# Row scales worked out four pairs at a time by refinement steps, and normalised tokens kept in memory between two stages

## The chip, the cores and the metric

The kernel runs on 1 core of one Trainium2 chip. The metric is the device time of one execution in microseconds (us). The kernel before took a median of 3192.24 us over 3 runs (3188.02 to 3192.92).

## The reference, cut to what matters

Input x has 384 x 384 positions (tokens) of 128 channels, in fp32. One metaformer layer is computed:

```
act = (x - mean) / sqrt(var + 1e-6)                    # over the channels
n = layer_norm(act, 1e-5) * ln_g + ln_b
left, right = (n@Wl+bl) * sigmoid(n@Wgl+bgl), (n@Wr+br) * sigmoid(n@Wgr+bgr)   # masked
out[i,j,c] = sum_k left[i,k,c] * right[j,k,c]
x1 = x + ((layer_norm(out) * cg + cb) @ Wo + bo) * sigmoid(n@Wg+bg)
t = layer_norm(x1)                                     # as rows of 384 tokens
logits = t @ gate_w.T + gate_b;  softmax over each row's tokens;  top 8 per expert
pooled tokens -> 64 experts of two layers (gelu) -> added to the chosen tokens of x1
```

What the change touches are the two normalisations of the finishing stage (of `out` and of `x1`: one over the root of a variance for each token) and the normalised tokens n, which both the projections and the gate need.

## The kernel before, in words

Five parts run one after the other: `prepare` (weights), `project`, `multiply`, `finish_rows`, `experts`. Within a part each engine runs its own program, written out by hand, and the programs meet at semaphores. The helper `steps` unrolls a body of steps into a hardware loop; in step `pair` an engine works on `pair + LEAD` for the work that it does ahead, and on `pair - LAG` for the rest.

`project` goes over 384 rows of 384 tokens. SyncE (SP) loads x in pairs of rows, VectorE (DVE) takes statistics, GpSimd (POOL) works out scale and shift for a pair of rows (`norm_scale`) and keeps them in `x_scale` and `x_shift`, ScalarE (ACT) normalises into `xn`, TensorE (PE) transposes and projects, DVE multiplies value and gate into `stage`. SP stores `stage` by blocks of 16 rows, in six pieces during the next block; the first piece waits until the block is gated (L353).

`multiply` forms the product over k, channel by channel, and stores it in `product_scratch`.

`finish_rows` goes over 192 pairs of rows. For a pair, in this order of data:

1. SP loads the product (`prodT`) and x (L745, L747), `LOAD` steps ahead.
2. ACT normalises x again with `x_scale` and `x_shift` (L875); PE transposes it (L811), ACT copies it, PE multiplies by the gate's weights (L826), ACT takes the tanh.
3. PE transposes the product (L819) and DVE takes its statistics (L947, "product records"); PE multiplies the product by Wo (L833).
4. POOL works out the scales of one pair's product and of another pair's x1 at once, 128x12 values (`half_scale`, L291 to L303): subtract, add, square, scale, add, and a power of -0.5 (L302). Where one operation needs the one before it, a `drain` stands between them.
5. DVE scales the result and adds a bias (L958, "bias"), applies the gate (L966, "apply"); POOL adds x (L780, "residual"), which gives `x1`; SP stores it.
6. DVE takes the statistics of x1 (L941, "x1 records"); after its scales are known, DVE divides the first row of the pair and POOL the second (L733, `x1n`).
7. PE transposes x1n (L841, "tokens1"), ACT copies it, PE forms the logits (L848), ACT copies them. After every four pairs DVE finds the 8 largest (L975) and their places (L984) and copies both (L979, L986); ACT takes the exponentials (L910).

The order inside a step matters. PE, for each of the two rows: gate, tokens, product, tokens1; the logits after the first row; at the end of the step the two outward products (L852 to L862). DVE: bias, apply, x1 records, x1n, product records, and in some steps the search (L988 to L1006). POOL: residual of both rows, x1n, scales (L792 to L801).

Of the kernel before, what the change touches and what calls it, by code (L numbers as in the profile page):

```python
# [75 lines left out]
def steps(eng, step, count, body, lead, first=1):  # L76
# [7 lines left out]
    for n in range((whole - 1) * body, (whole + 1) * body):  # L84
        step(Step(n // body, n % body, body, count))


def mk_metaformer(nc, x, mask, ln_g, ln_b, Wl, bl, Wr, br, Wgl, bgl, Wgr, bgr, cg, cb, Wo, bo, Wg, bg,
# [3 lines left out]
    prod_d = nc.dram_tensor("product_scratch", [C, N, N], F32).ap()  # L92

# [15 lines left out]
    with ExitStack() as keep:  # L109
# [7 lines left out]
        x_scale = sb("x_scale", [P, N, T])  # L117
        x_shift = sb("x_shift", [P, N, T])
        with ExitStack() as early:
# [7 lines left out]
            project(nc, tensors, x_rows, sides_d, ident, w_hi, w_lo, mask_T, x_scale, x_shift)  # L127
# [6 lines left out]
        finish_rows(nc, tensors, x_rows, out_rows, prod_d, ident, wg_c, wo_c, bo_bc, gate_wT, gate_b2,  # L134
                    x_scale, x_shift, cand_v, cand_i, exp_sum, w1_a, weight1)
        experts(nc, tensors, out_tokens, ident, x_scale, x_shift, cand_v, cand_i, exp_sum, w1_a, weight1,
# [154 lines left out]
def half_scale(pool, st, s, minus_half, done):  # L291
# [12 lines left out]


def project(nc, tensors, x_rows, sides_d, ident, w_hi, w_lo, mask_T, x_scale, x_shift):
# [4 lines left out]
    with ExitStack() as stack:  # L311
# [5 lines left out]
        xn = sb("xn", [P, U // 2, T, C])  # L317
# [10 lines left out]
        xn_done = sem("p1_xn")  # L328
        xn_pool = sem("p1_xn_pool")
# [10 lines left out]
        def _(sp):  # L340
# [31 lines left out]
            for b in range(NB - 2, NB):  # L372
                block_of_rows(b, b % 2)
            for piece in range(2 * T):
                store(NB - 1, (NB - 1) % 2, piece)
            for buf in range(2):
# [52 lines left out]
        def _(pool):  # L429
            pool.wait_ge(half_set, 1)  # L430

            def scales(row):
# [5 lines left out]
                after(pool, xT_done, row.number(2 - U // 2))  # L438
# [8 lines left out]
                pool.tensor_scalar(xn[:, (k + 1) % (U // 2), T - 1, :], xin[:, k + 1, (T - 1) * C:T * C],  # L447
                                   s[:, 3, at:at + 1], s[:, 5, at:at + 1], ALU.mult, ALU.add).then_inc(xn_pool, 1)
                pool.tensor_copy(x_scale[:, bass.ds(row.number(), 2), :], s[:, 3].rearrange("p (r t) -> p r t", t=T))
                pool.tensor_copy(x_shift[:, bass.ds(row.number(), 2), :], s[:, 5].rearrange("p (r t) -> p r t", t=T))  # L450
# [8 lines left out]
        def _(pe):  # L459
            def transposes(row):  # L460
# [5 lines left out]
                for t in range(T):  # L466
                    last = pe.transpose(ps_x[k % 2][:, t * P:(t + 1) * P], xn[:, k % (U // 2), t, :], ident[:])
# [26 lines left out]
        def _(act):  # L494
            def normalise(row):
                k = row.k
                act.wait_ge(scale_done, row.group(2, 1))
                after(act, xT_done, row.number(1 - U // 2))
                s = small[:, k // 2]
                for t in range(T - k % 2):  # L500
                    at = k % 2 * T + t
                    last = act.activation(xn[:, k % (U // 2), t, :], xin[:, k, t * C:(t + 1) * C], ACT.Identity,  # L502
# [159 lines left out]
def finish_rows(nc, tensors, x_rows, out_rows, prod_d, ident, wg_c, wo_c, bo_bc, gate_wT, gate_b2,  # L662
                x_scale, x_shift, cand_v, cand_i, exp_sum, w1_a, weight1):
# [5 lines left out]
    LOAD, NORM, TURN, WEIGH = 6, 3, 2, 1  # L669
    ADD, RECORD, NORM1, TURN1, LOGITS, SEARCH, PLACES, EXPS = 1, 2, 4, 5, 6, 7, 8, 8  # L670
# [3 lines left out]
    with ExitStack() as stack:  # L674
# [3 lines left out]
        xn = sb("xn3", [P, 2, 2, T, C])  # L678
# [4 lines left out]
        st = sb("st3", [P, 2, 2, 2, T, 6])  # L683
        small = sb("small3", [P, 4, 5, 4 * T])
        minus_half = sb("minus_half3", [P, 4 * T])
# [6 lines left out]
        exps = sb("exps", [P, GT])  # L692
# [8 lines left out]
        half_set = sem("p3_half")  # L701
# [3 lines left out]
        xn_done = sem("p3_xn")  # L705
# [3 lines left out]
        x1n_pool = sem("p3_x1n_pool")  # L709
# [20 lines left out]
        def over_std(eng, pair, h):  # L730

            s = small[:, (pair.k + RECORD) % 4]
            return eng.tensor_tensor(x1n[:, pair.k % 2, h], x1[:, pair.k, h].rearrange("p (t c) -> p t c", c=C),  # L733
                                     s[:, 3, (2 + h) * T:(3 + h) * T].rearrange("p (n o) -> p n o", o=1)
                                     .broadcast_to([P, T, C]), ALU.mult)

        @block.sync
        def _(sp):
# [16 lines left out]

            def step(pair):
                if (pair + LOAD).exists():
# [13 lines left out]
        def _(pool):  # L771
            pool.memset(minus_half[:], -0.5).then_inc(half_set, 1)  # L772
            pool.wait_ge(half_set, 1)

            def residual(pair, h):
                k = pair.k
                pool.wait_ge(gated, pair.number(h + 1, 2))
                if h == 0:
                    after(pool, stored[k], pair.group(U) * 16)
                pool.tensor_tensor(x1[:, k, h, :], branch[:, k % 2, h, :], xin[:, k, h, :],  # L780
                                   ALU.add).then_inc(x1_done, 1)

            def scales(pair):

                if (pair + TURN).exists():
                    pool.wait_ge(o_stats, pair.number(2 + 2 * TURN, 2))
                if (pair - RECORD).exists():
                    pool.wait_ge(x1_stats, pair.number(2 - 2 * RECORD, 2))
                half_scale(pool, st[:, pair.k % 2].rearrange("p a h t s -> p (a h t) s"), small[:, pair.k % 4],
                           minus_half, scales_done)  # L790

            def step(pair):  # L792
# [3 lines left out]
                if (pair - NORM1).exists():  # L796

                    after(pool, x1T_done, (pair - NORM1).number(-2, 2))
                    over_std(pool, pair - NORM1, 1).then_inc(x1n_pool, 1)
                if (pair + TURN).exists() or (pair - RECORD).exists():  # L800
                    scales(pair)  # L801

            steps(pool, step, HALF, U, TURN, first=2)

        @block.tensor
        def _(pe):
            def tokens(pair, h):
                pe.wait_ge(xn_done, pair.number(h + 1, 2))
                after(pe, xcp_done, pair.number(h, 2))
                for t in range(T):  # L810
                    last = pe.transpose(ps_x[:, t * P:(t + 1) * P], xn[:, pair.k % 2, h, t, :], ident[:])  # L811
# [25 lines left out]
            def tokens1(pair, h):  # L837
                pe.wait_ge((x1n_done, x1n_pool)[h], pair.number(1))
# [25 lines left out]
            steps(pe, step, HALF, U, TURN, first=2)  # L864

        @block.scalar
        def _(act):
            def normalise(pair, h):

                if h == 0:  # L870
                    act.wait_ge(loaded[pair.k], pair.group(U, 1) * 32)
                after(act, xT_done, pair.number(h - 3, 2))
                row = pair.number(h, 2)
                for t in range(T):
                    last = act.activation(xn[:, pair.k % 2, h, t, :], xin[:, pair.k, h, t * C:(t + 1) * C],  # L875
                                          ACT.Identity, bias=x_shift[:, bass.ds(row, 1), t],
                                          scale=x_scale[:, bass.ds(row, 1), t])
                last.then_inc(xn_done, 1)

# [15 lines left out]
            def expert_logits(pair):  # L895

                unit, slot = pair.k % GROUP, pair.k // GROUP
# [5 lines left out]
                act.activation(logits[:, slot, unit * N:(unit + 1) * N], ps_l[:],  # L903
                               ACT.Identity, bias=gate_b2[:]).then_inc(log_done, 1)

            def exponentials(pair):

                g, slot = pair.group(GROUP), pair.k // GROUP
                act.wait_ge(neg_done, pair.group(GROUP, 1))
                act.activation(exps[:], logits[:, slot, :], ACT.Exp, bias=neg_max[:, slot:slot + 1],  # L910
                               accum_out=exp_sum[:, bass.ds(g, 1)]).then_inc(exp_done, 1)

            def step(pair):
                turn, weigh, back = pair + TURN, pair + WEIGH, pair - TURN1
                for h in range(2):
                    for stage, at in ((gate, weigh), (tokens, turn), (normalise, pair + NORM), (tokens1, back)):
# [8 lines left out]
            steps(act, step, HALF, U, NORM, first=2)  # L925

        @block.vector
        def _(dve):
# [4 lines left out]
            def x1_normalise(pair):  # L933
                dve.wait_ge(scales_done, pair.number(1 + RECORD + TURN))
                after(dve, x1T_done, pair.number(-3, 2))
                over_std(dve, pair, 0).then_inc(x1n_done, 1)

            def x1_records(pair, h):
                dve.wait_ge(x1_done, pair.number(h + 1, 2))
                for t in range(T):  # L940
                    last = dve.bn_stats(st[:, (pair.k + RECORD) % 2, 1, h, t, :], x1[:, pair.k, h, t * C:(t + 1) * C])  # L941
                last.then_inc(x1_stats, 1)

            def product_records(pair, h):
                dve.wait_ge(oT_done, pair.number(h + 1, 2))
                for t in range(T):
                    last = dve.bn_stats(st[:, pair.k % 2, 0, h, t, :], ps_o[h][:, t * C:(t + 1) * C])  # L947
                last.then_inc(o_stats, 1)

            def bias(pair, h):  # L950
                s = small[:, (pair.k - TURN) % 4]
                dve.wait_ge(y_done, pair.number(h + 1, 2))
                if h == 0:
                    dve.wait_ge(scales_done, pair.number(1))
                y = ps_y[h]
                for t in range(T):
                    at = h * T + t
                    last = dve.scalar_tensor_tensor(y[:, t * C:(t + 1) * C], y[:, t * C:(t + 1) * C],  # L958
                                                    s[:, 3, at:at + 1], bo_bc[:], ALU.mult, ALU.add)
# [9 lines left out]
            def largest(pair):  # L969

                g, slot = pair.group(GROUP), pair.k // GROUP
                dve.wait_ge(log_done, pair.number(1))
                after(dve, exp_done, pair.group(GROUP, -1))
                dve.memset(neg_max[:, slot:slot + 1], 0.0)
                dve.max(top_v[:, slot, :], logits[:, slot, :]).then_inc(top_found, 1)  # L975
# [366 lines left out]
```

## Time and profile before

| | us |
|---|---|
| median of 3 runs | 3192.24 |
| profiled execution, its own time | 3186.64 |
| its span, first to last instruction | 3184.9 |
| PE busy | 2801.6 (88%) |
| DVE busy | 2652.3 (83%) |
| ACT busy | 2346.1 (74%) |
| POOL busy | 1974.4 (62%) |

The shares are averages over stages with different limits: the projections end at about 1085 us, the multiplication at about 1700 us, `finish_rows` at about 3074 us. A busy time counts an instruction's own span, so a drain or a wait is idle time. The granted clock of PE is 0.968 of full speed over the span. An idle time with the word "issue" is one in which the engine waited for nothing that the profile shows.

### The profile page before, as it was taken

What the parts mean: (1) busy time and instruction counts of PE and PEld (TensorE: products, weight loads), DVE (VectorE), ACT (ScalarE), POOL (GpSimd) and SP (SyncE); (2) the same over time, 40 slices, a digit from 0 to 9 for tenths busy, and PEclk for the clock granted to TensorE, in tenths of its full rate; (3) what the DMA queues carried; (4) which work ended last, traced back from release to release, by engine and by line L of the source; (5) the groups of instructions that cost most, each with busy time, mean ns of one, the idle gap of its engine ahead of it and who ended that gap; (6) DMA issues with size and microseconds to landing.
All of it is one profiled execution on the core that took longest, in us unless ns stands there. A gap on an engine that the chain in (4) does not pass through costs nothing. (4 is left out here: it accounts for less than half of the span.)

```text
span 3184.9 us, 78032 instructions
## 1 busy us (share of the span) xinstructions
PE 2801.6 (88%) x17591; PEld 2312.9 (73%) x17591; DVE 2652.3 (83%) x7714; ACT 2346.1 (74%) x5479; POOL 1974.4 (62%) x4474
## 2 busy tenths in 40 slices
PE   6999999999997599999998888888888888888835
PEld 4777777777775599999997676676767667676713
DVE  5899999999996477777776999999999999999952
ACT  5999999999996355555556888887888888888720
POOL 4777777777774000000004888888888888888860
PEclk8999999999998799999999999999999999999957
DMA  3888887777777899999988665555555556555436
GB/s 88 238 237 237 237 233 231 231 230 230 231 231 198 337 358 359 359 359 362 361 316 279 191 174 166 169 172 165 174 165 171 170 167 174 163 172 169 139 117 235
DMA packets 861519, 716.01 MB, mean 225 GB/s; under 512 B 19910, under 2 KB 807884, under 8 KB 849164
## 3 DMA queue, kind: packets, MB, share of 16 engines
q1 hardware_dynamic: 809740, 639.20, 65.0%
q10 hardware_dynamic: 51200, 75.51, 6.3%
q8 instruction: 28, 0.46, 0.1%
q0 software_dynamic: 512, 0.53, 0.1%
q14 instruction: 39, 0.32, 0.0%
HBM read 412.49 MB, written 302.25 MB: 224 GB/s over the span
## 5 line engine op out<-in xcount | busy, mean ns | idle before, releaser
L410 DVE SCALAR_TENSOR_TENSOR stage<-ps_w,mask_T,gates 128x256 f32 (+1 forms) x1152 | 496.0, 479 | 96.6 <-ACT gates L517 94.9
L587 ACT ACTIVATE hi<-raw 128x1152 fp32r (+1 forms) x256 | 304.7, 1241 | 287.4 <-PE ps_p L655 237.6
L479 PE MATMUL ps_w<-w_hi,xT_hi 128*128 128x512 f32 x1152 | 506.6, 440 | 3.0 <-DVE xT_lo L397 0.6
L619 DVE TENSOR_TENSOR lo<-raw,hi 128x1152 fp32r<-128x1152 f32 x256 | 336.3, 1355 | 202.1 <-ACT hi L587 147.5
L875 ACT ACTIVATE xn<-x,x_shift,x_scale 128x128 f32<-128x128 f32 x1152 | 482.4, 490 | 13.1 <-DMA x<-in_x_dram 13.1
L302 POOL TENSOR_TENSOR small<-small,minus_half 128x12 f32<-128x12 f32 x196 | 452.4, 2308 | 28.1 <-issue 0.4
L481 PE MATMUL ps_w<-w_hi,xT_lo 128*128 128x512 f32 x1152 | 455.3, 395 | 0.0
L480 PE MATMUL ps_w<-w_lo,xT_hi 128*128 128x512 f32 x1152 | 455.2, 395 | 0.0
L651 PE MATMUL ps_p<-hi 128*128 128x384 f32 x1152 | 391.7, 340 | 64.0 <-DVE lo L619 60.8
L517 ACT ACTIVATE gates<-ps_w 128x256 f32<-128x256 f32 x1152 | 392.7, 376 | 61.3 <-PE ps_w L481 56.5
L502 ACT ACTIVATE xn<-xin,small 128x128 f32<-128x128 f32 x960 | 410.9, 487 | 30.0 <-POOL small L444 19.9
L772 POOL MEMSET minus_half<- 128x12 f32 x1 | 0.1, 107 | 694.6 <-POOLq L537 694.6
L780 POOL TENSOR_TENSOR x<-branch,x 128x384 f32<-128x384 f32 x384 | 376.2, 1001 | 59.4 <-issue 59.4
L655 PE MATMUL ps_p<-hi,lo 128*128 128x384 f32 x1152 | 386.5, 335 | 0.0
L653 PE MATMUL ps_p<-lo,hi 128*128 128x384 f32 x1152 | 386.2, 335 | 0.0
L958 DVE SCALAR_TENSOR_TENSOR ps_y<-ps_y,small,bo_bc 128x128 f32<-128x128 f32 x1152 | 315.3, 347 | 68.8 <-POOL small L302 66.2
L826 PEld LDWEIGHTS ps_g<-wg_c,xnT 128*128 128x128 f32 x2304 | 287.7, 192 | 112.4 <-issue 112.4
L888 ACT ACTIVATE gates<-ps_g 128x384 f32<-128x384 f32 x384 | 188.1, 490 | 212.2 <-PE ps_g L826 206.6
L826 PE MATMUL ps_g<-wg_c,xnT 128*128 128x128 f32 x2304 | 339.9, 284 | 0.4 <-ACT gates L888 0.3
L841 PE MATMUL ps_t<-ident,x1n 128*128 128x128 f32 x1152 | 200.9, 284 | 155.3 <-POOL x1n L733 151.4
L833 PE MATMUL ps_y<-wo_c,prodT 128*128 128x128 f32 x2304 | 294.9, 278 | 34.3 <-DVE branch L966 34.2
L833 PEld LDWEIGHTS ps_y<-wo_c,prodT 128*128 128x128 f32 x2304 | 273.3, 192 | 45.5 <-DVE branch L966 45.5
(177 smaller groups left out, 6448.7 us busy)
## 6 DMA issues: line engine op xcount, KB each, us to landing
sides_scratch<-stage SPq DMA_DIRECT2D x144, 1024.0 KB, 6.7
raw<-sides_scratch SPq DMA_DIRECT2D x96, 1536.0 KB, 8.4
xin<-in_x_dram SPq DMA_DIRECT2D x192, 384.0 KB, 6.9
product_scratch<-prod ACTq DMA_DIRECT2D x128, 576.0 KB, 8.4
prodT<-product_scratch SPq DMA_DIRECT2D x192, 384.0 KB, 4.2
x<-in_x_dram SPq DMA_DIRECT2D x192, 384.0 KB, 4.8
out_dram<-x SPq DMA_DIRECT2D x192, 384.0 KB, 3.2
w_a<-in_L_ffn_weight_dram SPq DMA_DIRECT2D x8, 2048.0 KB, 13.2
```

What stands on the lines that cost most here:

```text
L302: pool.tensor_tensor(s[:, 3], s[:, 1], minus_half[:], ALU.pow).then_inc(done, 1)
L410: dve.scalar_tensor_tensor(stage[:, bass.ds(buf, 1), t, :, :, ii // 2, :, ii % 2].rearrange("p b s g c -> p (b s g) c"), ps_w[tile][:, 0:2 ...
L479: pe.matmul(dst[:], hi[:, at], w_hi[:], start=True, stop=False)
L480: pe.matmul(dst[:], hi[:, at], w_lo[:], start=False, stop=False)
L481: pe.matmul(dst[:], lo[:, at], w_hi[:], start=False, stop=True).then_inc(proj_done, 1)
L502: last = act.activation(xn[:, k % (U // 2), t, :], xin[:, k, t * C:(t + 1) * C], ACT.Identity, bias=s[:, 5, at:at + 1], scale=s[:, 3, at:a ...
L517: act.activation(gates[:, tile, :], ps_w[tile][:, 2 * C:4 * C], ACT.Sigmoid).then_inc(sig_done, 1)
L651: pe.matmul(ps[k * RT + r][:], hi[k][:, 0, t, at], hi[k][:, 1, t, :], start=(t == 0), stop=False)
L655: last = pe.matmul(ps[k * RT + r][:], lo[k][:, 0, t, at], hi[k][:, 1, t, :], start=False, stop=(t == T - 1))
L826: last = pe.matmul(ps_g[:, t * C:(t + 1) * C], xnT[pair.k % 2 * 2 + h][:, t * P:(t + 1) * P], wg_c[:], start=True, stop=True)
L833: last = pe.matmul(ps_y[h][:, t * C:(t + 1) * C], prodT[pair.k][:, h, t * P:(t + 1) * P], wo_c[:], start=True, stop=True)
L875: last = act.activation(xn[:, pair.k % 2, h, t, :], xin[:, pair.k, h, t * C:(t + 1) * C], ACT.Identity, bias=x_shift[:, bass.ds(row, 1), t ...
```

## The change

Four edits. (1) `half_scale` no longer takes a power; the new `inverse_root` finds one over the root by an integer first guess and two refinement steps, 11 instructions of POOL that each need the one before. It is called once in four steps (`BATCH`), on 128x48 values: the statistics of four pairs of products and of four pairs of x1. (2) `project` stores `xn` (16 rows of it now, not 8) to `normal_scratch`, and POOL no longer copies scale and shift; `finish_rows` loads the normalised tokens instead of working them out on ACT. (3) POOL divides both rows of x1 in one instruction; DVE no longer divides. (4) POOL copies the 8 largest and their places, not DVE; the exponentials write over the logits. Leads and lags grow with the batch. In `experts`, two tiles that shared memory with `x_scale` and `x_shift` get memory of their own.

```
+def inverse_root(pool, y, v, a, b):
+    def then():
+        pool.drain()
+    pool.tensor_scalar(y.bitcast(U32), v.bitcast(U32), -0.5, float(0x5F1FFFF9), ALU.mult, ALU.add)
+    then()
+    pool.tensor_tensor(a, y, y, ALU.mult)
+    then()
+    pool.tensor_tensor(a, a, v, ALU.mult)
+    then()
+    pool.tensor_scalar(a, a, -0.703952253, 0.703952253 * 2.38924456, ALU.mult, ALU.add)
+    then()
+    pool.tensor_tensor(y, y, a, ALU.mult)
...
+    pool.tensor_scalar(b, a, 0.375, -1.25, ALU.mult, ALU.add)
...
+    pool.tensor_scalar(b, b, 1.0, 1.875, ALU.mult, ALU.add)
+    then()
+    return pool.tensor_tensor(y, y, b, ALU.mult)
 def half_scale(...):
-    pool.tensor_tensor(s[:, 3], s[:, 1], minus_half[:], ALU.pow).then_inc(done, 1)
+    inverse_root(pool, s[:, 3], s[:, 1], s[:, 0], s[:, 2]).then_inc(done, 1)

 project, SP:
+            def keep_normal(pair, j):
+                sp.wait_ge(xT_done, pair * 2 + 2)
+                sp.dma_start(xn_d[bass.ds(pair, 1)].rearrange("n p r t c -> p (n r t c)"),
+                             xn[:, 2 * j:2 * j + 2].rearrange("p r t c -> p (r t c)")).then_inc(xn_kept[j], 16)
...     block_of_rows, after load and store of step j:
+                    if j > 0 or not isinstance(b, int) or b > 0:
+                        keep_normal(b * PAIRS + j - 1, (j - 1) % PAIRS)
 project, POOL:
-                pool.tensor_copy(x_scale[:, bass.ds(row.number(), 2), :], ...)
-                pool.tensor_copy(x_shift[:, bass.ds(row.number(), 2), :], ...)

 finish_rows:
-    LOAD, NORM, TURN, WEIGH = 6, 3, 2, 1
-    ADD, RECORD, NORM1, TURN1, LOGITS, SEARCH, PLACES, EXPS = 1, 2, 4, 5, 6, 7, 8, 8
+    LOAD, PRODUCT, TURN, WEIGH = 7, 5, 2, 1
+    ADD, RECORD, NORM1, TURN1, LOGITS, SEARCH, PLACES, EXPS = 1, 2, 7, 8, 9, 10, 11, 12
+    BATCH = 4
+    XN, LOAD_XN = 4, 5
 SP:
+            def load_normal(pair):
+                after(sp, xT_done, pair.number(2 - 2 * XN, 2))
+                sp.dma_start(xn[:, pair.k % XN]..., xn_d[bass.ds(pair.number(), 1)]...).then_inc(xn_in[pair.k % XN], 16)
 POOL:
+            def x1_normalise(pair):
+                seen = pair + RECORD
+                pool.wait_ge(scales_done, seen.group(BATCH, 3))
+                after(pool, x1T_done, pair.number(-2, 2))
+                pool.tensor_tensor(x1n[...both rows...], x1[:, pair.k]..., small[...]....broadcast_to([P, 2 * T, C]),
+                                   ALU.mult).then_inc(x1n_done, 1)
             def step(pair):
                 if (pair - ADD).exists():
                     for h in range(2):
                         residual(pair - ADD, h)
                 if (pair - NORM1).exists():
+                    x1_normalise(pair - NORM1)
+                ended = pair - EXPS
+                if ended.exists() and ended.k % GROUP == GROUP - 1:
+                    keep_found(ended)
+                if pair.k % BATCH == BATCH - 1 and (...):
                     scales(pair)
 PE, in a step, for h in 0, 1 (the logits after h = 0, outward after both):
-                    for stage, at in ((gate, weigh), (tokens, turn), (product, turn), (tokens1, back)):
+                    for stage, at in ((gate, weigh), (tokens, turn), (product, pair + PRODUCT), (tokens1, back)):
 PE, tokens1:
-                pe.wait_ge((x1n_done, x1n_pool)[h], pair.number(1))
+                if h == 0:
+                    pe.wait_ge(x1n_done, pair.number(1))
 ACT:
-            def normalise(pair, h): ...
 DVE, bias:
-                    dve.wait_ge(scales_done, pair.number(1))
+                    dve.wait_ge(scales_done, seen.group(BATCH, 3))      # seen = pair - PRODUCT
 DVE, step:
-                if (pair - NORM1).exists():
-                    x1_normalise(pair - NORM1)
-                        product_records(pair + TURN, h)
+                        product_records(pair + PRODUCT, h)
```

## Rows read from the trace of the kernel before

**Rows 1.** Busy time by stage: projections, multiplication, finishing (x: instructions; clock, DMA share, GB/s).
```profile
60.00:1080.00 1020.00, 963.26 (x4571) 739.77 (x4571) 870.79 (x2624) 880.75 (x2448) 726.74 (x2604) 0.97 0.79 231
...
1120.00:1650.00 530.00, 520.37 (x2912) 502.14 (x2911) 387.94 (x432) 300.39 (x323) 0.00 (x0) 1.00 0.97 362
...
1760.00:3050.00 1290.00, 1095.30 (x8408) 889.17 (x8405) 1207.89 (x4180) 1035.39 (x2459) 1139.00 (x1666) 0.99 0.57 165
```

**Rows 2.** Groups of POOL, 1850 to 2900 us: count | busy us, mean ns | idle before.
```profile
L302 POOL TENSOR_TENSOR small<-small,minus_half 128x12 f32<-128x12 f32 x150 | 346.3, 2308 | 21.3
L780 POOL TENSOR_TENSOR x<-branch,x 128x384 f32<-128x384 f32 x301 | 295.0, 1001 | 49.0 <-issue 49.0
...
L733 POOL TENSOR_TENSOR x1n<-x,small 128x384 f32<-128x384 f32 x151 | 124.9, 827 | 0.0
...
L300 POOL TENSOR_TENSOR small<-small 128x12 f32<-128x12 f32 x151 | 51.0, 338 | 22.2
L294 POOL TENSOR_TENSOR small<-st 128x12 f32<-128x12 f32 x151 | 33.6, 223 | 0.0
...
L297 POOL TENSOR_TENSOR small<-small 128x12 f32<-128x12 f32 x151 | 31.4, 208 | 21.5
```

**Rows 3.** Timeline of DVE, one step and the searches: start us, us, instructions.
```profile
2307.68 1.75 DVE L975 MAX8 top_v<-logits 128x8 f32<-128x1536 f32 x1
...
2309.47 0.15 DVE L977 TENSOR_SCALAR neg_max<-top_v 128x1 f32<-128x1 f32 x1
...
2310.27 1.64 DVE L958 SCALAR_TENSOR_TENSOR ps_y<-ps_y,small,bo_bc 128x128 f32<-128x128 f32 x6
2311.83 1.00 DVE L966 SCALAR_TENSOR_TENSOR branch<-gates,ps_y 128x384 f32<-128x384 f32 x2
2312.75 1.24 DVE L941 BATCH_NORM_STATS2 st<-x 128x6 f32<-128x128 f32 x6
2313.92 0.53 DVE L733 TENSOR_TENSOR x1n<-x,small 128x384 f32<-128x384 f32 x1
2314.38 1.27 DVE L947 BATCH_NORM_STATS2 st<-ps_o 128x6 f32<-128x128 f32 x6
2315.58 0.06 DVE L984 MATCH_VALUE_LOAD top_i<-top_v,logits 128x8 f32 x1
2315.64 1.74 DVE L984 FIND_INDEX8 top_i<-top_v,logits 128x8 uint32<-128x1536 f32 x1
```

**Rows 4.** Timeline of PE and POOL in one step of the finishing stage.
```profile
2301.31 0.49 PE L841 MATMUL ps_t<-ident,x1n 128*128 128x128 f32 x3
...
2303.62 0.49 PE L819 MATMUL ps_o<-ident,prodT 128*128 128x128 f32 x3
...
2304.20 0.82 POOL L733 TENSOR_TENSOR x1n<-x,small 128x384 f32<-128x384 f32 x1
...
2305.08 0.55 PE L841 MATMUL ps_t<-ident,x1n 128*128 128x128 f32 x3 [0.96 <-POOL x1n L733]
```

**Rows 5.** Groups of POOL over the whole span: operations on one tensor.
```profile
L447 POOL TENSOR_SCALAR xn<-xin,small 128x128 f32<-128x128 f32 x192 | 87.0, 453 | 37.0 <-issue 37.0
...
L298 POOL TENSOR_SCALAR small<-small 128x12 f32<-128x12 f32 x196 | 39.1, 199 | 13.3
...
L444 POOL TENSOR_SCALAR small<-small 128x6 f32<-128x6 f32 x192 | 38.1, 199 | 30.5 <-issue 30.5
```

**Rows 6.** Timeline of SP's queue over one block of the projections.
```profile
610.58 0.40 SPq L354 DMA_DIRECT2D sides_scratch<-stage  x1
...
632.53 6.26 SPq L344 DMA_DIRECT2D xin<-in_x_dram  x3
651.20 0.40 SPq L354 DMA_DIRECT2D sides_scratch<-stage  x1
```

**Rows 7.** Timeline: first bias, last bias and last exponentials of the finishing stage.
```profile
1712.53 1.65 DVE L958 SCALAR_TENSOR_TENSOR ps_y<-ps_y,small,bo_bc 128x128 f32<-128x128 f32 x6 [0.35 <-POOL small L302]
...
3034.12 1.65 DVE L958 SCALAR_TENSOR_TENSOR ps_y<-ps_y,small,bo_bc 128x128 f32<-128x128 f32 x6 [0.69 <-POOL small L302]
...
3071.51 1.57 ACT L910 ACTIVATE exps<-logits,neg_max 128x1536 f32<-128x1536 f32 x1 [2.02 <-DVE neg_max L977]
```

More of the change, by code:

```diff
@@ L73, in exists, with steps @@
         return not isinstance(self.q, int) or 0 <= self.number() < self.count
-def steps(eng, step, count, body, lead, first=1):
+def steps(eng, step, count, body, lead, first=1, more=0):
     for n in range(-lead, first * body):
@@ L83, in steps @@
             step(Step(q, k, body, count))
-    for n in range((whole - 1) * body, (whole + 1) * body):
+    for n in range((whole - 1) * body, (whole + 1) * body + more):
         step(Step(n // body, n % body, body, count))
@@ L328, in project @@
         xn_done = sem("p1_xn")
+        xn_kept = [sem(f"p1_xn_kept{n}") for n in range(U // 2)]
         xn_pool = sem("p1_xn_pool")
@@ L373, in _ @@
                 block_of_rows(b, b % 2)
+            keep_normal(N // 2 - 1, PAIRS - 1)
             for piece in range(2 * T):
                 store(NB - 1, (NB - 1) % 2, piece)
+            for j in range(PAIRS):
+                sp.wait_ge(xn_kept[j], 16 * NB)
             for buf in range(2):
@@ L497, in normalise @@
                 act.wait_ge(scale_done, row.group(2, 1))
-                after(act, xT_done, row.number(1 - U // 2))
+                after(act, xT_done, row.number(1 - U))
+                after(act, xn_kept[k // 2], row.q * 16)
                 s = small[:, k // 2]
@@ L728, in finish_rows, with slot, columns @@
         block = stack.enter_context(nc.Block())
[L730 to L735, printed above, removed]
+        def slot(step):
+            return step.k // BATCH % 2
+        def columns(step, kind, h):
+            at = ((kind * BATCH + step.k % BATCH) * 2 + h) * T
+            return slice(at, at + T)
         @block.sync
@@ L796, in step @@
                 if (pair - NORM1).exists():
-                    after(pool, x1T_done, (pair - NORM1).number(-2, 2))
-                    over_std(pool, pair - NORM1, 1).then_inc(x1n_pool, 1)
-                if (pair + TURN).exists() or (pair - RECORD).exists():
+                    x1_normalise(pair - NORM1)
+                ended = pair - EXPS
+                if ended.exists() and ended.k % GROUP == GROUP - 1:
+                    keep_found(ended)
+                if pair.k % BATCH == BATCH - 1 and ((pair + PRODUCT).exists() or (pair - (RECORD + BATCH - 1)).exists()):
                     scales(pair)
-            steps(pool, step, HALF, U, TURN, first=2)
+            steps(pool, step, HALF, U, PRODUCT, first=2, more=4)
         @block.tensor
@@ L854, in step @@
                 for h in range(2):
-                    for stage, at in ((gate, weigh), (tokens, turn), (product, turn), (tokens1, back)):
+                    for stage, at in ((gate, weigh), (tokens, turn), (product, pair + PRODUCT),
+                                      (tokens1, back)):
                         if at.exists():
@@ L862, in step @@
                         outward(weigh, h)
-            steps(pe, step, HALF, U, TURN, first=2)
+            steps(pe, step, HALF, U, PRODUCT, first=2, more=4)
         @block.scalar
         def _(act):
[L868 to L878, printed above, removed]
             def tokens(pair, h):
@@ L895, in expert_logits @@
             def expert_logits(pair):
-                unit, slot = pair.k % GROUP, pair.k // GROUP
+                unit, place = pair.k % GROUP, pair.k // GROUP
                 act.wait_ge(l_done, pair.number(1))
@@ L915, in step @@
                 for h in range(2):
-                    for stage, at in ((gate, weigh), (tokens, turn), (normalise, pair + NORM), (tokens1, back)):
+                    for stage, at in ((gate, weigh), (tokens, turn), (tokens1, back)):
                         if at.exists():
@@ L923, in step @@
                     exponentials(ended)
-            steps(act, step, HALF, U, NORM, first=2)
+            steps(act, step, HALF, U, TURN, first=2, more=4)
         @block.vector
@@ L1006, in step, with experts @@
                     places(ended)
-            steps(dve, step, HALF, U, TURN, first=2)
-def experts(nc, tensors, out_tokens, ident, x_scale, x_shift, cand_v, cand_i, exp_sum, w1_a, weight1,
+            steps(dve, step, HALF, U, PRODUCT, first=2, more=4)
+def experts(nc, tensors, out_tokens, ident, cand_v, cand_i, exp_sum, w1_a, weight1,
             weight2):
```

143 lines of the change are left out of this document (81 added, 62 removed).

## The prediction

> **What bounds the kernel now.** Read the busy times by stage first [rows 1]. The change leaves the multiplication alone (its DMA share is 0.97), so two stages matter. In the projections PE is busy 963 of 1020 us, and the DMA engines 0.79 of the time. In the finishing stage no engine is full, but two come close: DVE 1208 and POOL 1139 of 1290 us, with PE at 1095. Then take POOL's groups [rows 2]. For one pair POOL needs two residuals (2 x 0.98, from 295.0 us for 301), one x1n (0.83), the power (2.31) and five short operations, and behind each operation that needs the one before it there is a gap: 21.5 us over 151, or 0.142 us. With 49.0 us over 150 pairs (0.33 us) idle before the residual this fills a pair. So POOL sets the pace, and PE is seen waiting for POOL's x1n [rows 4]. From the first bias to the last it is 3034.12 - 1712.53 = 1321.6 us for 191 pairs [rows 7], 6.92 us a pair or 27.7 us for four.
>
> **The change, part by part.**
>
> *The scales, once for four pairs.* They cost POOL 16 instructions on 128x48 values. A tensor-tensor of 12 columns takes 0.208 us, one of 384 columns 0.98 [rows 2], so each column costs about 2.1 ns and 48 columns take about 0.28. The two that read the statistics start at 0.223 [rows 2]; I take 0.32. A tensor-scalar takes 0.199 at 6 and at 12 columns and 0.453 at 128 [rows 5]; at 48 that is between 0.20 and 0.27, and I take 0.25. That makes 2 x 0.32 + 9 x 0.28 + 5 x 0.25 = 4.4 us. 13 of them stand behind a drain: 9 tensor-tensors at 0.142 [rows 2] and 4 tensor-scalars at 0.16 (30.5 us over 192, [rows 5]), 1.9 us. Call the whole chain C = 6.3 us. With every instruction at its 12-column price C is 5.2. At 0.36, 0.30 and 0.27 us and gaps of 0.16 it is 6.9, and 7.1 if the first guess, which reads and writes integers and has no row, costs double.
>
> Before, a pair paid this whole list with the power, over 4 us; now it is C/4 = 1.6. POOL's work for four pairs falls to about 4 x (1.96 + 0.33 + 1.48) + 6.3 + the copies, some 22 us. That is no longer the pace. But the four pairs' scales now stand in one piece in POOL's queue, and that is where I expect the gain to go.
>
> *x1n on POOL alone.* 768 columns: the group has 0.827 at 384 [rows 2], and (0.827 - 0.208) / 372 = 1.7 ns a column, so 1.48 us; twice the row, 1.65, is the upper end. The Trainium skill's page "GPSIMD Engine Reference", section 3.1, gives 2.6 cycles at 1.2 GHz for an element of a two-input operation, 2.17 ns, and advises VectorE for such work; by that it is 1.66 us, and the forecast below would be 9 us later. The row stands against the rule here, because it costs less for an element than the rule has.
>
> *DVE* loses its x1n, 0.46 us from start to start, and its two copies behind the searches. A step is then bias 1.56, apply 0.92, x1 records 1.17, product records 1.20, in all 4.85; the search for the largest adds 1.94, that for the places 1.80 [rows 3]. Four steps: 23.1 us.
>
> *ACT* loses the normalisation. It was busy 1035 of 1290 us [rows 1] and off the path, so this gains nothing.
>
> *The walk round one batch.* Number the steps by their remainder by 4. POOL works the scales out in step 3; DVE searches for the largest in step 1 and for the places in step 2. Let t = 0 be the end of DVE's apply in step 3. DVE's records end at 2.37, and only then may POOL start the scales, which end at 8.7. The residual that was ready at 0 is queued behind them, as its x1n is: 0.33 + 1.96 + 1.48, so x1n is there at 12.4. DVE goes through step 0 (4.85, to 7.2) and waits for the scales with the bias of step 1, until 8.7. Its x1 records and the first half of its product records end at 12.9. PE in step 1 reaches tokens1 at about 8.5 (outward from 6.0, then gate, tokens, product) and waits there for that x1n until 12.4. Only behind tokens1 come the logits, the second row's gate and tokens, and the second row's product. From tokens1's start to that product's end PE needs 2.31 + 0.49 = 2.80 [rows 4]: it is there at 15.2. So DVE's second half of the product records (0.60) waits from 12.9 to 15.2. It then has the search for the largest 1.94, step 2 4.85, places 1.80 and bias and apply of step 3 2.48.
>
> Sum: 2.37 + 6.3 + 0.33 + 1.96 + 1.48 + 2.80 + 0.60 + 1.94 + 4.85 + 1.80 + 2.48 = 26.9. Three hand-overs at 0.06 (POOL's x1n ends at 2305.02, PE starts at 2305.08, [rows 4]) make 27.1 us for four pairs, against 27.7. What is late next is PE in step 1, not POOL's work.
>
> 191/4 x (27.7 - 27.1) = 28 us gained.
>
> *Head and tail.* Before the first bias five pairs of products must be loaded, not three, and three pairs of tokens: 2 x 0.79 + 3 x 0.39 MB (from the shapes), at the 362 GB/s of the multiplication [rows 1] 7.6 us more. From the last bias to the end of the last exponentials it is now 3073.1 - 3034.1 = 39.0 us [rows 7]. The new tail is bias and apply 2.5, records 1.2, scales 6.3, residual 2.3, four x1n 5.9, another scales 6.3, three x1n at PE's pace of about 3 (an estimate from 2.80, [rows 4]) 9, then tokens1, logits, two searches and the exponentials, some 10: 44 us, 5 more. Together -28 + 13 = -15 us.
>
> *The projections.* Each pair of rows now stores 0.39 MB more. In one block SP issues from 610.6 to 638.8 and then waits for the gating until 651.2 [rows 6]: 9.4 MB in 28.2 us, 335 GB/s, and 12.4 us in which nothing moves. The new 3.1 MB take 8.7 us at 362 GB/s [rows 1], 9.4 at 335. They fit into the gap with 3 us to spare, and I cost them at nothing; at the stage's mean of 231 GB/s they would take 13.6, 1.2 too many, times 24 blocks 29 us. POOL's two copies go, but POOL is busy 727 of 1020 us there [rows 1]; nothing gained. In the finishing stage 75 MB more are 209 us at 362 GB/s on a share of 0.57 of 1290 us; there is room.
>
> **The rivals.**
>
> *Looser than the walk.* If x1n comes before PE needs it, the wait in step 1 goes and only DVE's wait for the scales stays: 23.1 + (2.37 + 6.3 - 7.2) = 24.6 us, 3.1 less, 148 us in all; with head and tail 3054. The near-full DVE speaks for it; against it is that POOL's queue and PE's order of work put the x1n behind the scales.
>
> *Slower: the refinement chain is longer than the power it replaces.* C sits once in each batch's path with nothing beside it, at 48 us for each us of C. Above C = 6.6 the gain is gone, above 6.75 the kernel is slower. At 7.1 it takes 3210; if DVE held up POOL's short operations as often as it does L300 (0.338 against 0.208 for its twin L297 [rows 2]), nine of them add 1.2 us, and C = 7.5 gives 3229. For it: no row has 48 columns, and integers have none. Against it: the DVE instruction that runs beside L300 is the x1n, which goes. [...]
>
> *The stores choke the projections.* At 231 GB/s, +29 us: 3201 instead of 3172.
>
> **How the numbers follow.** 3186.6 - 15 = 3172 on the profiled execution's own time, which lies 5.6 us under the median of the runs; on the median that is 3177, which I forecast. Chances: the walk as it stands 0.62 (its own range 3145 to 3205), looser 0.12, the longer chain 0.18, the choked stores 0.08. The range takes in C from 5.2 (-52 us) to 7.5 and leaves the looser case out: 3115 to 3230. A change under 0.2% (6.4 us) cannot be told from none here. Within the walk two thirds fall clearly below, a fifth on either side of nothing: faster 0.62 x 0.66 + 0.12 = 0.53, same 0.62 x 0.20 + 0.03 = 0.15, slower 0.32.
>
> **What would show it.** After the change: POOL's 16 instructions from the first subtract to the last product in 6.3 us, 50 times; PE's tokens1 waiting about 4 us for x1n once in four steps; DVE waiting some 1.5 us before a bias for the scales and 2.3 us before product records for PE, 48 times each; the first bias some 8 us later after the stage's start. The projections end where they did, with a DMA share above 0.9. It is wrong if PE's tokens1 wait is short, if C is off by over 0.5 us, or if the projections grow.

## The result, and the profile after

The kernel after takes 3259.51 us (median of 4 runs, 3258.05 to 3265.86), the kernel before 3192.05 (4 runs on the same chip): the ratio is 1.0218, with a 95% interval from 1.0200 to 1.0235. The forecast was 3177, in a range from 3115 to 3230. The profiled execution after took 3258.05 us with a span of 3256.3, 71.4 us longer than the span before.

First the busy time by stage, as in [rows 1]; the stages end elsewhere now, so the stretches differ.

```profile
60.00:1040.00 980.00, 932.23 (x4508) 719.27 (x4506) 866.51 (x2613) 856.91 (x2437) 678.82 (x2226) 0.98 1.02 311
1120.00:1620.00 500.00, 491.83 (x2745) 473.51 (x2745) 365.12 (x406) 281.74 (x304) 0.00 (x0) 1.00 0.96 356
1760.00:3110.00 1350.00, 1142.41 (x8383) 958.72 (x8381) 1061.24 (x3877) 652.09 (x1372) 834.54 (x1391) 0.91 0.66 209
```

In the finishing stage POOL and DVE have lost work (POOL 834.54 of 1350 us), and yet the stage is longer. The granted clock of TensorE there is 0.91, where it was 0.99.

The places of [rows 7] in the kernel after, from the timeline:

```profile
1703.80 1.65 DVE L1018 SCALAR_TENSOR_TENSOR ps_y<-ps_y,small,bo_bc 128x128 f32<-128x128 f32 x6
...
3097.74 1.63 DVE L1018 SCALAR_TENSOR_TENSOR ps_y<-ps_y,small,bo_bc 128x128 f32<-128x128 f32 x6
...
3145.06 1.57 ACT L975 ACTIVATE logits<-logits,neg_max 128x1536 f32<-128x1536 f32 x1 [3.82 <-DVE top_i L1044]
```

With the start of the multiplication (its first rounding by ACT, 1063.83 us before, 1042.07 after) and the first load of the finishing stage in SP's queue (1698.64, 1681.73) the 71.4 us fall into six parts (us):

| part | before | after | difference | forecast |
|---|---|---|---|---|
| up to the multiplication | 1063.8 | 1042.1 | -21.8 | 0 |
| multiplication | 634.8 | 639.7 | +4.9 | 0 |
| first load to first bias | 13.9 | 22.1 | +8.2 | +7.6 |
| first bias to last bias | 1321.6 | 1393.9 | +72.3 | -28 |
| last bias to end of last exponentials | 39.0 | 48.9 | +9.9 | +5 |
| experts | 111.8 | 109.7 | -2.1 | 0 |

The loss stands in the 191 steps between first and last bias. Scales start 29.4 us apart there (28 starts from 1901.0 to 2695.9 us), where the walk had 27.1. The waits of the stretch from 1900 to 2900 us, 34 batches (us in total, times, longest):

```profile
POOL small L323 <- DVE st L1007: 155.2, 34, 4.6
PE ps_t L916 <- POOL x1n L837: 148.9, 34, 4.7
DVE st L1007 <- PE ps_o L893: 139.2, 34, 4.4
...
DVE ps_y L1018 <- POOL small L317: 53.3, 34, 1.6
```

Each wait that the walk named is there once in a batch, in the mean: PE for x1n 4.4 us (forecast about 4), DVE for the scales 1.57 (1.5), and DVE for PE's product 4.1, where the walk had 2.3. The step in which they meet, in the timeline of the kernel after:

```profile
2313.39 0.33 POOL L323 TENSOR_TENSOR small<-st 128x48 f32<-128x48 f32 x1 [4.57 <-DVE st L1007]
...
2319.38 0.28 POOL L317 TENSOR_TENSOR small<-small 128x48 f32<-128x48 f32 x1
2319.69 1.65 DVE L1018 SCALAR_TENSOR_TENSOR ps_y<-ps_y,small,bo_bc 128x128 f32<-128x128 f32 x6 [1.56 <-POOL small L317]
2320.09 1.95 POOL L828 TENSOR_TENSOR x<-branch,x 128x384 f32<-128x384 f32 x2 [0.43 <-issue]
...
2321.99 1.47 POOL L837 TENSOR_TENSOR x1n<-x,small 128x768 f32<-128x768 f32 x1
...
2323.59 0.90 PE L916 MATMUL ps_t<-ident,x1n 128*128 128x128 f32 x3 [4.45 <-POOL x1n L837]
...
2324.41 1.55 PE L923 MATMUL ps_l<-x1T,gate_wT 128*64 128x384 f32 x4
...
2325.89 1.65 PE L900 MATMUL ps_g<-wg_c,xnT 128*128 128x128 f32 x6
...
2327.34 0.85 PE L885 MATMUL ps_x<-ident,xn 128*128 128x128 f32 x3
...
2327.98 0.85 PE L893 MATMUL ps_o<-ident,prodT 128*128 128x128 f32 x3
...
2328.86 0.69 DVE L1007 BATCH_NORM_STATS2 st<-ps_o 128x6 f32<-128x128 f32 x3 [4.37 <-PE ps_o L893]
```

The scales take 2313.39 to 2319.66, 6.27 us (forecast C = 6.3), and x1n 1.47 (1.48). Then look at PE. Three transposes take 0.90 or 0.85 us, where [rows 4] has 0.49 for three; from the start of tokens1 to the end of the product (2327.98 + 0.85) PE needs 5.24 us and not 2.80. Here is the busy time around that wait, with the granted clock as the third figure from the end of each row; the last row is the same stretch of an earlier batch:

```profile
2313.00:2319.00 6.00, 6.00 (x51) 5.13 (x49) 5.13 (x22) 3.84 (x11) 3.75 (x15) 1.00 0.00 0
2319.20:2323.60 4.40, 0.01 (x1) 0.02 (x1) 3.53 (x13) 0.19 (x1) 3.83 (x6) 0.94 0.10 15
2323.60:2328.80 5.20, 5.20 (x20) 3.69 (x21) 0.89 (x5) 1.47 (x3) 5.10 (x5) 0.50 0.99 313
2329.50:2335.00 5.50, 5.50 (x45) 4.73 (x45) 5.46 (x18) 2.94 (x7) 2.81 (x3) 0.97 1.08 363
...
2206.20:2210.70 4.50, 4.49 (x21) 3.30 (x22) 0.91 (x5) 1.45 (x3) 4.50 (x5) 0.62 1.00 308
```

PE works without a gap at clock 1.00 (2.4 GHz), idles 4.4 us, and then does the very chain for which DVE waits at 0.50 (1.2 GHz). Not every batch is alike: of the 34 from 1900 to 2900 us, 22 take 5.23 to 5.25 us from tokens1 to the product's end, at the low clock throughout, and 12 take 4.42 to 4.48, at the low clock for a part of it (0.62 in the mean of the last row). The mean is 4.96.

### The profile page after: what moved, and what is told of

It reads as the page before. It is cut to its first block and busy times, and to the rows that moved or that the text cites. A ratio compares the mean times of both kernels' runs of the same rounds, so it can differ in the third digit from the quotient of the medians.

```text
span 3256.3 us, 76012 instructions
## 1 busy us (share of the span) xinstructions
PE 2843.6 (87%) x17591; PEld 2384.3 (73%) x17591; DVE 2516.5 (77%) x7426; ACT 1926.4 (59%) x4327; POOL 1609.9 (49%) x3825
## 5 line engine op out<-in xcount | busy, mean ns | idle before, releaser
L323 POOL TENSOR_TENSOR small<-st 128x48 f32<-128x48 f32 x51 | 17.1, 336 | 939.7 <-DVE st L1007 932.8
L558 ACT ACTIVATE gates<-ps_w 128x256 f32<-128x256 f32 x1152 | 403.0, 380 | 75.0 <-PE ps_w L521 56.8
L900 PEld LDWEIGHTS ps_g<-wg_c,xnT 128*128 128x128 f32 x2304 | 316.8, 209 | 136.1 <-issue 109.8
L1007 DVE BATCH_NORM_STATS2 st<-ps_o 128x6 f32<-128x128 f32 x1152 | 250.4, 287 | 209.7 <-PE ps_o L893 209.7
L916 PE MATMUL ps_t<-ident,x1n 128*128 128x128 f32 x1152 | 214.8, 300 | 216.2 <-POOL x1n L837 210.2
L900 PE MATMUL ps_g<-wg_c,xnT 128*128 128x128 f32 x2304 | 372.6, 303 | 0.8 <-ACT gates L952 0.7
L957 ACT ACTIVATE x1T<-ps_t 128x384 f32<-128x384 f32 x384 | 189.0, 492 | 296.3 <-PE ps_t L916 272.7
L916 PEld LDWEIGHTS ps_t<-ident,x1n 128*128 128x128 f32 x1152 | 150.5, 155 | 237.0 <-issue 198.7
L837 POOL TENSOR_TENSOR x1n<-x,small 128x768 f32<-128x768 f32 x192 | 282.1, 1470 | 27.9 <-PE ps_t L916 27.6
```

Of the source, the lines that this page charges most:

```text
L558: act.activation(gates[:, tile, :], ps_w[tile][:, 2 * C:4 * C], ACT.Sigmoid).then_inc(sig_done, 1)
L900: last = pe.matmul(ps_g[:, t * C:(t + 1) * C], xnT[pair.k % 2 * 2 + h][:, t * P:(t + 1) * P], wg_c[:], start=True, stop=True)
L916: last = pe.transpose(ps_t[:, t * P:(t + 1) * P], x1n[:, pair.k % 2, h, t, :], ident[:])
```

## The experiments

Theory A was that the walk is right except for this clock. B: PE is slow behind the wait for another reason. C: DVE's own work sets the pace and PE's chain doesn't matter.

**e1: PE kept at work while it waits.** In the step in question PE transposes the identity 36 times into the bank of tokens1 before it waits for x1n; its wait for that bank now stands ahead of them.

```
+ if h == 0 and (pair + TURN1).k % BATCH == 1:
+     after(pe, x1cp_done, pair.number(0, 2))
+     for n in range(36):
+         pe.transpose(ps_t[:, n % T * P:(n % T + 1) * P], ident[:], ident[:])
```

> The changed kernel, and in each step with remainder 1 TensorE turns a constant 36 times (about 4 us of transposes whose result is overwritten) before it waits for x1n; the order of all other work is the same. Theory A: the batch's walk of the prediction is right, and what it missed is that after the 4.4 us wait TensorE's granted clock is at about half, so that from tokens1 to the second row's product takes 5.2 us (2323.59 to 2328.83 in the trace after) instead of 2.8. Then here the granted clock of the stage is back at 0.98 or more, this stretch takes 2.8 us, a batch 27.1 us instead of 29.4, and the time is 3259 - 48 x 2.3 = about 3150 us. Theory B: TensorE's transposes are slow there for another reason (the stage moves 213 GB/s, before 169): the stretch stays at 5.2 us and the time at 3259 us or above.

Measured: 3164.88 us, ratio to before 0.9912 (0.9895 to 0.9929). PE in the timeline of this kernel, and the busy time behind the wait with the clock, 1.00:

```profile
2310.74 4.09 PE L916 MATMUL ps_t<-ident 128*128 128x128 f32 x36
2315.59 0.55 PE L921 MATMUL ps_t<-ident,x1n 128*128 128x128 f32 x3 [0.75 <-POOL x1n L838]
2316.07 0.87 PE L928 MATMUL ps_l<-x1T,gate_wT 128*64 128x384 f32 x4
2316.86 0.94 PE L901 MATMUL ps_g<-wg_c,xnT 128*128 128x128 f32 x6
2317.63 0.49 PE L886 MATMUL ps_x<-ident,xn 128*128 128x128 f32 x3
2317.96 0.49 PE L894 MATMUL ps_o<-ident,prodT 128*128 128x128 f32 x3
```

```profile
2315.60:2318.40 2.80, 2.80 (x21) 2.03 (x22) 0.96 (x5) 1.06 (x3) 2.80 (x3) 1.00 0.96 305
```

Useless work of 4 us in each batch made the kernel 95 us faster. From tokens1 to the product's end it is 2.86 us in each of 30 batches, the walk's 2.80; a batch takes 27.34 (28 intervals from 1922.3 to 2687.9), the walk's 27.1. The chain is 2.10 us shorter than its mean in the kernel after, and so is the batch (29.44 there). A is shown; B and C fall, for the work and its order are otherwise the same. From first bias to last bias this kernel takes 1300.5 us (1705.85 to 3006.39), 21 fewer than the kernel before; the forecast had 28. The expected 3150 was 15 us too low: it had 2.3 us for each of 48 batches.

**e2: a shorter chain of scales.** The second step of refinement, six instructions, is left out, so the scales are less exact.

```
- pool.tensor_tensor(a, y, y, ALU.mult)
...
- return pool.tensor_tensor(y, y, b, ALU.mult)
+ return pool.tensor_tensor(y, y, a, ALU.mult)
```

> The changed kernel without the second refinement step: it leaves out 6 of the 11 instructions of the inverse root, so the scales are less exact. The chain on GpSimd is 6.27 us in the trace after; 4 x (0.28 + 0.142) + 2 x (0.23 + 0.16) = 2.5 us go. If the chain stands alone in each batch's path, as the prediction has it: 2.5 us a batch, 3259 - 118 = 3141 us with the clock still falling behind a wait of 1.9 us, and 3030 us if behind so short a wait it does not fall (theory A: another 2.4 us a batch). If VectorE's own work set the pace (theory C), nothing would change: 3259 us.

Measured: 3073.23 us, ratio 0.9626 (0.9604 to 0.9649), between the two expectations. Busy time around PE's wait, columns as before:

```profile
2298.40:2300.40 2.00, 0.06 (x1) 0.00 (x0) 2.00 (x8) 0.31 (x1) 2.00 (x3) 1.00 0.29 26
2300.40:2301.70 1.30, 1.27 (x7) 0.51 (x7) 1.30 (x7) 0.49 (x1) 1.30 (x2) 0.96 0.68 239
2301.70:2304.70 3.00, 3.00 (x16) 2.98 (x15) 0.03 (x2) 0.98 (x2) 3.00 (x4) 0.50 1.09 340
...
2326.80:2329.70 2.90, 2.90 (x21) 2.13 (x22) 0.95 (x5) 1.15 (x3) 2.90 (x3) 1.00 0.91 293
```

The scales take 3.82 us (2292.74 to 2296.56), 2.45 less, and the wait is 2.0 us. In this batch the clock still fell, but later: tokens1 and the logits ran at 2.4 GHz, the rest at 1.2, and the chain took 4.2 us instead of 5.24. So it is in 14 of 31 batches (3.80 to 4.49 us); in the other 17 the clock did not fall and the chain took 2.86, as in the last row. The mean is 3.44, 1.52 less than in the kernel after. That and the 2.45 of the scales are 3.97 of the 4.0 us that a batch lost (25.4, 30 intervals from 1912.1 to 2674.9). So the chain of scales does stand whole in the path, one for one, as the walk had it.

**e3: the search later.** DVE's searches and the exponentials come a step later.

```
- SEARCH, PLACES, EXPS = 10, 11, 12
+ SEARCH, PLACES, EXPS = 11, 12, 13
```

> The changed kernel with the two searches and the exponentials one step later (SEARCH, PLACES, EXPS = 11, 12, 13): the search for the places then stands on VectorE between its records of step 3 and the bias of step 0, beside the scales on GpSimd. By the walk the loop through GpSimd and TensorE stays, and one search of 1.8 us leaves VectorE's part of it: 27.7 us a batch, 3259 - 48 x 1.7 = about 3177 us; VectorE's wait for the scales before a bias goes from 1.6 us to about nothing, TensorE's wait for x1n stays at 4 us and the clock as low. If the batch is set by VectorE's whole work (theory C), the searches cost the same wherever they stand: 3259 us.

Measured: 3220.42 us, ratio 1.0088 (1.0071 to 1.0105). DVE's wait for the scales went, as expected, but a batch takes 28.6 us (27 intervals from 1924.7 to 2695.6) and not 27.7. PE still waits 3.6 us, and behind that wait the same rows are slow; PE in the timeline, the last row from the next batch:

```profile
2306.43 0.54 PE L916 MATMUL ps_t<-ident,x1n 128*128 128x128 f32 x3 [3.61 <-POOL x1n L837]
2306.90 1.37 PE L923 MATMUL ps_l<-x1T,gate_wT 128*64 128x384 f32 x4
2308.20 1.65 PE L900 MATMUL ps_g<-wg_c,xnT 128*128 128x128 f32 x6
2309.64 0.85 PE L885 MATMUL ps_x<-ident,xn 128*128 128x128 f32 x3
2310.28 0.63 PE L893 MATMUL ps_o<-ident,prodT 128*128 128x128 f32 x3
...
2334.64 0.90 PE L916 MATMUL ps_t<-ident,x1n 128*128 128x128 f32 x3 [3.54 <-POOL x1n L837]
```

It is 4.5 us from tokens1 to the product's end in this batch and 4.72 in the mean of 28, against 4.96 in the kernel after. The expectation had the clock as low as before, so the clock is not what it missed: the search that went out of the loop was to give 1.7 us a batch, and the batch fell by 0.9. Part of it came back as waiting: behind the late product records, where the kernel after searches, DVE in this batch idles 0.37 us before its next bias (2312.01 us) and waits 0.24 us for PE in the records behind it (2316.58). The rest was not followed up.

**e4: PE turns the tokens one step later,** when x1n has long been there; x1n gets four buffers.

```
- TURN1, LOGITS, SEARCH, PLACES, EXPS = 8, 9, 10, 11, 12
+ TURN1, LOGITS, SEARCH, PLACES, EXPS = 9, 10, 11, 12, 13
- x1n = sb("x1n", [P, 2, 2, T, C])
+ x1n = sb("x1n", [P, 4, 2, T, C])
- after(pool, x1T_done, pair.number(-2, 2))
+ after(pool, x1T_done, pair.number(-6, 2))
```

> The changed kernel with TensorE's tokens1 and all behind it one step later (TURN1, LOGITS, SEARCH, PLACES, EXPS = 9, 10, 11, 12, 13) and four x1n buffers instead of two, so that an x1n may come a step late. By the walk TensorE's wait for x1n goes, with it the low clock, and with the search beside the scales VectorE's wait too: a batch is then VectorE's own 23.2 us, 3259 - 48 x 6.2 = about 2960 us, and the granted clock of the stage 0.98 or more. Rival: TensorE (5.7 us a step by the trace of before, 22.8 a batch) or GpSimd's queue takes over, 25 us a batch, 3050 us. If neither wait was the cause, 3259 us.

Measured: 3046.84 us, ratio 0.9536 (0.9509 to 0.9563): the rival's figure, 87 us above the first expectation. PE's wait for x1n is gone, the clock is 0.99 from 1900 to 2700 us, and a batch takes 24.9 us (31 intervals from 1906.8 to 2678.8). The waits around the product that are left, from 1900 to 2900 us, 39 batches:

```profile
PEld ps_o L893 <- issue: 72.8, 39, 2.4
PE ps_o L893 <- DMA x<-in_x_dram: 64.8, 39, 2.1
DVE st L1007 <- PE ps_o L893: 48.6, 39, 3.0
```

PE now waits for a load, 1.7 us a batch in the mean and 2.1 at most. SP may load a pair only when the residual of the pair that had the buffer is done, and that residual is queued behind the scales.

**e5: e4, and the product's load apart from that of x.** Only the load of x waits for a residual; the product's goes out a step earlier.

```
+ def load_product(pair):
+     after(sp, y_done, pair.number(2 - 2 * U, 2))
+     sp.dma_start(prodT[k][:], ...).then_inc(loaded[k], 16)
...
+ if (pair + (LOAD + 1)).exists():
+     load_product(pair + (LOAD + 1))
```

> The kernel that turns the tokens one step later (e4, 25.6 us for four pairs), with the load of the product apart from the load of x: the product's load waits for PE's outward multiplication alone and goes out before SP waits for a residual, and POOL waits for x itself. Theory: in e4 the next wait on the ring is PE's for the load (2.1 us a batch), because SP holds the product's load back until a residual that is queued behind the scales; without it DVE's own work sets the pace, 4 x 5.2 us of steps plus 3.7 us of searches, 24.5 us a batch, 48 x 1.1 us less than e4, about 2995 us. Rival: the load is late only because everything is, and POOL, with the scales of 6.3 us behind its residuals and normalisations, keeps the pace: within 10 us of e4, 3040 us.

Measured: 2985.10 us, ratio 0.9347 (0.9331 to 0.9362). A batch takes 23.6 us (33 intervals from 1916.6 to 2693.9), 1.3 less than in e4; the 25.6 that the expectation gives e4 is not its batch, which is the 24.9 above. Busy time from 1900 to 2700 us:

```profile
1900.00:2700.00 800.00, 779.59 (x6250) 663.05 (x6247) 783.73 (x2887) 508.17 (x1036) 610.28 (x1020) 1.00 0.80 267
```

The clock is 1.00, and DVE, the third figure behind the stretch's length, is busy 98% of the time; the walk had its own work at 23.1 us a batch. PE shows 97%. Of PE's waits for other engines there, 15.0 of 19.2 us are for DVE's apply, which speaks for DVE as the pace, but no run tells the two apart. With both waits out, this kernel is 6.5% faster than the kernel before and 274 us faster than the kernel after.

**p1: the projections without POOL's copies.** The kernel before, with the two copies out.

```
- pool.tensor_copy(x_scale[:, bass.ds(row.number(), 2), :], s[:, 3]...)
- pool.tensor_copy(x_shift[:, bass.ds(row.number(), 2), :], s[:, 5]...)
+ pool.memset(x_scale[:], 1.0)
+ pool.memset(x_shift[:], 0.0)
```

> The kernel before without POOL's two copies of the scale and the shift in each pair of rows of the projections (L449, L450); the scales and shifts that the finishing stage then reads are constants, so its values are left out, its work is not. Theory: POOL sets the pace of the projections, 5.05 us for a pair of rows by the start-to-start time of its instructions, and the copies with the drains behind them are what the changed kernel took away: 192 pairs by about 0.11 us, 22 us less, 3170 us. Rival one: the gain came from the buffer of normalised tokens, which the change made 16 rows deep: this kernel stays at 3192 us. Rival two: it came with the removal, but the 192 stores of the change ate a part: then this kernel gains more than 22 us, down to 0.3 us a pair, 3134 us.

Measured: 3169.89 us, ratio 0.9926 (0.9909 to 0.9943); the multiplication starts at 1043.08 us, 20.8 earlier.

**p2: the deeper buffer alone.** The kernel before with `xn` of U instead of U // 2 rows.

> The kernel before with the projections' buffer of normalised tokens 16 rows deep instead of 8, as the change has it, and the two copies kept. Theory that POOL's copies made the difference: no change, 3192 us. Rival, that the depth made it: 22 us less, 3170 us.

Measured: 3191.54 us, ratio 0.9997 (0.9987 to 1.0006): no difference. So the copies were the 22 us. The stores of the change cost nothing: with them the multiplication starts at 1042.07 us, in p1 without them at 1043.08.

## Why the prediction was wrong

**The step that failed: "From tokens1's start to that product's end PE needs 2.31 + 0.49 = 2.80".** Both durations were read in [rows 4] from a tokens1 before which PE had not waited (the 0.96 us there stand before the second row's), at clock 1.00, but the walk puts PE there behind a wait of 4 us, and there it works at 0.50 for all or a part of the chain. The term is 4.96 in the mean, 5.24 in most batches. Put into the walk, 27.1 + 2.16 = 29.3 us a batch, against 29.4 measured. e1 gives the term back by the clock alone. The rest of the walk held: C, x1n, DVE's wait for the scales, and the place of what is late next. Over 47 batches the term is about 102 us, and that is the whole difference between the forecast gain of 28 us and the loss of 72; it alone set the sign. None of the prediction's signs of being wrong would have told it: PE's wait was as long as said, C was 6.27 and the projections did not grow. Only DVE's wait for PE, 4.1 us for 2.3, did.

The trace of before had rows for it, which I did not look for. At its end, where no other pair fills the wait, PE waits for the same tile for longer. Behind a wait of 2.20 us the outward products, 1.50 us a little earlier, take 2.77. PE in the timeline, and then the busy time there with the clock, 0.57 and later 0.50:

```profile
3023.64 1.50 PE L833 MATMUL ps_y<-wo_c,prodT 128*128 128x128 f32 x12
...
3030.00 0.65 PE L841 MATMUL ps_t<-ident,x1n 128*128 128x128 f32 x3 [2.20 <-POOL x1n L733]
3030.45 2.77 PE L833 MATMUL ps_y<-wo_c,prodT 128*128 128x128 f32 x12
...
3043.95 0.90 PE L841 MATMUL ps_t<-ident,x1n 128*128 128x128 f32 x3 [3.05 <-POOL x1n L733]
```

```profile
3030.00:3034.00 4.00, 4.00 (x20) 3.65 (x22) 3.40 (x11) 1.07 (x3) 3.48 (x6) 0.57 0.33 98
...
3040.90:3043.90 3.00, 0.00 (x0) 0.00 (x0) 1.44 (x7) 0.00 (x0) 2.78 (x5) 0.50 0.00 0
```

Before the wait of 3.05 us the clock was low already, so the 0.90 us show what the transposes cost at 0.50 and not which wait lowered it. The mean of 0.99 in [rows 1] told that PE had no long waits then (108 waits for x1n from 1900 to 2900 us, 1.0 us in the mean and 1.4 at most, clock 1.00), not what one would cost. The Trainium skill's page "TensorE: Matmul & The Clock Gate", Part 1, has the two levels: an array that has idled runs at 1.2 GHz until it has been busy for a while. The rows agree in the two levels and in the idle time ahead of the low one; the forecast should have weighed it, for the walk itself made the idle time.

**The same clock is in the tail.** I took three x1n at "PE's pace of about 3" us. In the kernel after the tokens of the last three pairs start on PE at 3127.00, 3130.89 and 3134.74 us, 3.9 us apart, and the clock there is 0.50; a few us earlier, at clock 1.00, two such starts are 2.49 apart (3117.84 and 3120.33). Busy time and clock of those last three:

```profile
3127.00:3138.00 11.00, 9.59 (x30) 3.90 (x30) 0.91 (x1) 3.43 (x8) 3.11 (x4) 0.50 0.00 0
```

At 3.9 instead of 3 the three cost 2.7 us, of the 4.9 by which the tail came out longer than forecast; the rest was not followed up.

**"POOL's two copies go, but POOL is busy 727 of 1020 us there; nothing gained": wrong by 22 us.** Without this second error, which went the other way, the miss on the whole time would have been 22 us larger. The share of busy time hid that POOL set the pace. Its timeline in the kernel before, over the end of one pair of rows and the start of the next:

```profile
603.13 0.20 POOL L275 TENSOR_TENSOR small<-st 128x6 f32<-128x6 f32 x1
...
607.50 0.45 POOL L447 TENSOR_SCALAR xn<-xin,small 128x128 f32<-128x128 f32 x1 [0.19 <-issue]
607.90 0.19 POOL L449 COPY x_scale<-small 128x6 f32 x1
608.03 0.19 POOL L450 COPY x_shift<-small 128x6 f32 x1
608.18 0.21 POOL L275 TENSOR_TENSOR small<-st 128x6 f32<-128x6 f32 x1
```

From one L275 to the next it is 5.05 us, and in between POOL waits for no other engine: what is not busy time are the gaps behind drains. Over the stage L275 runs from 29.5 to 998.9 us, 5.075 us for each of 191 pairs; in the kernel after (where L275 is the second of the pair's instructions) it runs from 29.6 to 975.4, 4.952 each, and without the copies (p1) from 29.7 to 975.5, the same. The copies take 0.28 us of the chain (607.90 to 608.18), and 0.12 of it is gained; about 0.13 turns into idle time before the next pair's first instruction (1.7 us over 186 of them before, 25.3 over 185 in p1).

**The stores.** "They fit into the gap" was right. A block of SP's queue now takes 39.6 us (597.43 to 637.07), where [rows 6] has 40.6, with a DMA share of 1.02.

**The head** was right, 8.2 against 7.6 us, and by the loads, as it was worked out: the DMA share from first load to first bias is 0.99. **The multiplication** took 4.9 us longer, though its code is the same. In all kernels with the changed finishing stage it took 638.0 to 640.4 us, in the three others 634.8 to 635.7. What does that was not tried; it stays open.

**The rivals.** "Looser than the walk" did not come by itself, but e5 shows that it was to be had, at 23.6 us a batch. The longer chain of scales, the rival with the right sign, was not the reason: C is 6.27 us. POOL's short operations took 0.23 to 0.29 us each, and the two that read the statistics 0.32 and 0.33, with DVE's bias and records beside them. The Trainium skill's page "SBUF — State Buffer", section "Who interferes with whom", has it that a VectorE instruction with at most one input in SBUF, outside its two-port modes, does not contend with GpSimd. The trace agrees: none of these operations is stretched, as L300 was before. The times given with the rivals (3210, 3229, 3201) stand on the profiled execution's own time; on the median C = 7.5 gives 3235, which is outside the range. The 3054 of the looser case does not come out of its terms (3186.6 - 148 + 13 = 3052, or 3057 on the median).

**x1n** was right, 1.47 against 1.48 us. But the row that it came from, 0.827 us at 384 columns, is 2.15 ns a column and so did not by itself stand against the rule that the prediction sets it against. The run does: 768 columns are 1.91 ns a column, and each added column cost 1.67.

## What to carry to other kernels

Work that is put together in one piece holds up everything queued behind it on its engine; move the reader of what comes late one step down the loop, and its loads too. Where a change makes PE wait, cost the work behind the wait from a row that stands behind a wait of that length, not from the steady state: here it was up to 1.9 times as long, and the path went through it. And judge what an in-order engine is worth to the pace by the time from one start to the next, not by its share of busy time.

## What the runs showed of the hardware

- A kernel in which PE does useless work can be faster than one in which PE waits: 36 transposes of a constant a batch, 4.09 us, took 95 us off the kernel and held the clock at 1.00.
- Where the clock falls behind a wait is not told by the wait's length alone. In the kernel after, the first three transposes took 0.90 us behind each wait of 4.44 to 4.73 us (22 of 34) and 0.54 to 0.89 behind those of 3.82 to 4.18. In e3, waits of 3.54 to 3.63 us had them at 0.90 in 16 of 28 batches and at 0.54 or 0.55 in 10. In e2 they took 0.54 behind every wait (1.37 to 2.26 us), and the clock fell in the instructions that followed in 14 of 31.
- An operation of two inputs and 768 columns on POOL, one of them repeated along the columns, took 1.470 us, against 0.827 for 384 columns: 1.7 ns for each added column; a tensor-scalar on integers took what one on floats takes (0.23 us at 48 columns).
